# Squaring the attention weights of a two-layer transformer block on GpSimd alone instead of on VectorE and GpSimd together

### What does this kernel compute?

```python
def _shepards_mha(Q, K, V):
    q2 = jnp.sum(Q * Q, axis=-1, keepdims=True)
    k2 = jnp.sum(K * K, axis=-1, keepdims=True)
    sq = q2 + jnp.swapaxes(k2, -1, -2) - 2.0 * jnp.einsum('bhqd,bhkd->bhqk', Q, K)
    dist = jnp.sqrt(jnp.maximum(sq, 0.0))
    W = (SHEP_EPS + dist) ** (-SHEP_P)                 # SHEP_EPS = 1e-4, SHEP_P = 2
    W = W / (SHEP_EPS + jnp.sum(W, axis=-1, keepdims=True))
    return jnp.einsum('bhqk,bhkd->bhqd', W, V)
...
x = L0_attn_X
xn = _layernorm(x, axis=-1)
s = _L0_attn_ref(xn, ...)                              # _shepards_mha, 2048 x 2048 weights per head
g = _silu(_L0_ffn_ref(xn, ...))                        # relu(h)**2 between two ternary matrices
x = x + s * g
...                                                    # layer one: cosine attention, another feed-forward
return x
```

### What does the change do?

GpSimd squares all 2048 columns of both units of a pair in one instruction, and VectorE squares only four pairs among the last seven, after all guards. The product with the values follows 17 units behind the scores instead of 16, and waits for the one engine that squared its pair. VectorE's order becomes all guards with the work beside them. Batches are 4, 8, 41 times 12, and 8 units instead of 4, 42 times 12, and 4.

```diff
-    LAG_PV = 16
-    AHEAD = 4
-    POOL_SQ = 1152
-    sizes = [4] + [BATCH] * ((TOTAL - 8) // BATCH) + [4]
+    LAG_PV = 17
+    sizes = [4, 8] + [BATCH] * ((TOTAL - 20) // BATCH) + [8]
...
+    dve_squares = range(TOTAL - 14, TOTAL, 4)
+    pool_squares = [g for g in range(0, TOTAL, 2) if g not in dve_squares]
...
-                pe.wait_ge(s_wd, g // 2 + 1)
-                pe.wait_ge(s_wp, g // 2 + 1)
+                pair = g - g % 2
+                if pair in dve_squares:
+                    pe.wait_ge(s_wd, dve_squares.index(pair) + 1)
+                else:
+                    pe.wait_ge(s_wp, pool_squares.index(pair) + 1)
...
             def squares(g):
                 dve.wait_ge(s_sg, g + 2)
-                part = lane(g, 2)[:, :, POOL_SQ:T]
-                nc.vector.tensor_tensor(part, part, part, ALU.mult).then_inc(s_wd, 1)
+                nc.vector.tensor_tensor(lane(g, 2), lane(g, 2), lane(g, 2), ALU.mult).then_inc(s_wd, 1)
...
-            def guards(first, last):
-                for g in range(first, min(last, TOTAL)):
-                    guard(g)
-                    beside(g)
-
-            guards(0, starts[1] + 1)
-            for i in range(NB):
-                done = starts[i + 1] + 1
-                for p, g in enumerate(range(starts[i], starts[i + 1], 2)):
-                    squares(g)
-                    if 1 <= p <= AHEAD:
-                        guards(done, done + 1)
-                        done += 1
-                if i + 1 < NB:
-                    guards(done, starts[i + 2] + 1)
+            for g in range(TOTAL):
+                guard(g)
+                beside(g)
+            for g in dve_squares:
+                squares(g)
             for g in range(TOTAL, TOTAL + KT + 6):
                 beside(g)
 
         @block.gpsimd
         def _(pool):
-            for g in range(0, TOTAL, 2):
+            for g in pool_squares:
                 pool.wait_ge(s_sg, g + 2)
-                part = lane(g, 2)[:, :, 0:POOL_SQ]
-                nc.gpsimd.tensor_tensor(part, part, part, ALU.mult).then_inc(s_wp, 1)
+                nc.gpsimd.tensor_tensor(lane(g, 2), lane(g, 2), lane(g, 2), ALU.mult).then_inc(s_wp, 1)
```

### Where does the old version spend its time?

The page is one execution under the profiler, slowest core; times in us unless marked ns, Lnnn a source line. Parts: engine busy times, 40 slices in busy tenths (PEclk is TensorE's granted clock), DMA queues, the critical chain, the costliest instruction groups (busy, mean ns, idle before and its releaser), DMA issues. The chain is left out here.

```text
span 7376.2 us, 50889 instructions
## 1 busy us (share of the span) xinstructions
PE 4072.6 (55%) x17072; PEld 1364.0 (18%) x17072; DVE 6674.0 (90%) x6188; ACT 6220.0 (84%) x2171; POOL 3912.4 (53%) x1134
## 2 busy tenths in 40 slices
PE   6666666666666665744545445444454545444455
PEld 3211211121111113311111111111111111111112
DVE  7788888888888886699999999999999999999997
ACT  3577777777777774489999999999999999999997
POOL 0255555555555552045566555665556655566554
PEclk8777777777777777856656655566565656666656
DMA  4200100010010003400000000000000000000002
GB/s 152 71 18 16 23 16 18 16 23 16 18 22 17 18 16 113 140 13 8 14 8 11 11 7 15 8 11 11 7 15 7 14 8 14 8 14 8 8 12 94
DMA packets 448860, 192.01 MB, mean 26 GB/s; under 512 B 348038, under 2 KB 429849, under 8 KB 446698
## 3 DMA queue, kind: packets, MB, share of 16 engines
q1 hardware_dynamic: 448618, 188.89, 10.2%
HBM read 112.52 MB, written 76.28 MB: 26 GB/s over the span
## 5 line engine op out<-in xcount | busy, mean ns | idle before, releaser
L1306 POOL TENSOR_TENSOR work<-work 128x1776 f32<-128x1776 f32 (+3 forms) x696 | 2149.0, 3088 | 55.3
L965 POOL TENSOR_TENSOR work<-work 128x2304 f32<-128x2304 f32 x256 | 1464.5, 5751 | 1146.0 <-ACT work L863 1146.0
L1098 PE MATMUL psS<-q_stack,k_stack 96*128 96x512 bf16 x2048 | 1030.5, 605 | 1766.6 <-DVE work L1214 1702.0
L858 ACT ACTIVATE work<-work 128x4096 f32<-128x4096 f32 x256 | 922.6, 3616 | 653.9 <-DVE work L873 653.4
L1303 POOL TENSOR_SCALAR work<-work 128x1776 f32<-128x1776 f32 (+2 forms) x174 | 290.8, 1671 | 1969.4 <-ACT work L1188 1962.1
L873 DVE TENSOR_SCALAR work<-psS 128x1024 f32<-128x1024 f32 x1024 | 1196.5, 1212 | 122.9 <-PE psS L777 122.8
L777 PE MATMUL psS<-q_stack,k_stack 102*128 102x512 bf16 x2048 | 715.9, 449 | 960.3 <-DVE work L873 919.1
L1209 DVE TENSOR_SCALAR work<-psS 128x1024 f32<-128x1024 f32 x1024 | 1204.4, 1217 | 40.9 <-PE psS L1098 16.3
L1214 DVE TENSOR_TENSOR work<-psS,work 128x1024 f32<-128x1024 f32 x1024 | 1199.5, 1212 | 0.0
L1220 DVE SCALAR_TENSOR_TENSOR work<-work 128x2048 f32<-128x2048 f32 x512 | 1138.9, 2282 | 30.1 <-ACT work L1184 30.1
L879 DVE TENSOR_TENSOR work<-work 128x1792 f32<-128x1792 f32 x256 | 875.4, 3420 | 295.2 <-ACT work L863 295.1
(11 more groups left out here) (139 smaller groups left out, 3594.0 us busy)
## 6 DMA issues: line engine op xcount, KB each, us to landing
qk_parts<-work SPq DMA_DIRECT2D x64, 384.0 KB, 3.3
q_stack<-qk_parts SPq DMA_DIRECT2D x384, 64.0 KB, 2.4
k_stack<-qk_parts SPq DMA_DIRECT2D x384, 64.0 KB, 2.3
xT_store<-work SPq DMA_DIRECT2D x2, 4096.0 KB, 15.2
v_store<-work SPq DMA_DIRECT2D x16, 512.0 KB, 3.5
v_tile<-v_store SPq DMA_DIRECT2D x64, 128.0 KB, 2.8
ffn_in<-xT_store SPq DMA_DIRECT2D x64, 128.0 KB, 2.8
y_store<-ffn_out SPq DMA_DIRECT2D x64, 128.0 KB, 2.4
```

Of the source, the lines that this page charges most:

```text
L858: nc.scalar.activation(lane(g, 2), lane(g, 2), ACT.Ln, scale=1.0 / (SHEP_EPS * SHEP_EPS))\
L965: nc.gpsimd.tensor_tensor(part, part, part, ALU.mult).then_inc(s_wp, 1)
L1098: last = nc.tensor.matmul(m.psS[half][:, q * 512:(q + 1) * 512], m.k_stack[b][0:ROWS, kt * P:(kt + 1) * P], m.q_stack[b][0:ROWS, c:c + 512 ...
L1306: nc.gpsimd.tensor_tensor(part, part, part, ALU.mult).then_inc(s_pp, 1)
```

### How fast was the old version?

| | |
|---|---|
| median of 3 runs | 7380.81 us (7377.25 to 7380.9) |
| profiled execution | 7377.96 us, span 7376.2 us |
| busy over the span | PE 55%, DVE 90%, ACT 84%, POOL 53% |
| granted TensorE clock, mean | 0.681 of full speed |

### Did it help?

Run time went down by 8.9%.

The changed kernel takes 6725.76 us (median of 4 runs, 6724.67 to 6727.72) against 7380.85 us for the kernel before, run beside it (7377.25 to 7381.51). The ratio is 0.9114, with a 95% interval of 0.9098 to 0.9129: 655 us less.

The account below looks back on a forecast made before the run. ScalarE was taken to bound the first attention stage at 46.4 us a batch, 1 us of allowance included. Gaining 14.2 us times 42 batches, about 596 us, less some 10 for ramp and tail, gave 6795 us, range 6720 to 6940.

Parts of the forecast that it names:

- ScalarE waits for VectorE's guards, 15.3 us a batch, and this is what can be won.: First attention stage: of 60.6 us a batch, ScalarE idles 15.3 us, nearly all behind VectorE's guards; its own work is 45.3.
- GpSimd's 5.74 us hold waiting for VectorE.: GpSimd's square of 2304 columns: 4.20 us is work, 1.60 us waiting, as the two engines' squares exclude each other.
- the rival: GpSimd's squares: 5.74 us for 2304 columns is its own rate; batch 61.2 us, kernel 7405 us; no separate chance given.
- A pair on GpSimd alone costs 7.45 us, a batch 44.7 us.: GpSimd squaring all 4096 columns of a pair: 1.82 ns a column, about 7.45 us a pair, 44.7 us a batch.
- The ring frees its lanes in time.: The ring's lanes in the first attention stage come free for ScalarE's next batch with about 10 us to spare.
- ScalarE becomes the limit with GpSimd close behind.: First attention stage after the change: ScalarE's 45.3 us a batch limits, GpSimd's 44.7 us just under it.
- A batch of 46.4 us: 45.3 of ScalarE's work, 1 us for jitter, waits and the clock, rounded up.: First attention stage's batch: ScalarE's work plus 1 us for jitter, two-operand VectorE waits and half-clock TensorE; gain 14.2 us.
- 10 us for ramp and tail: Ramp and tail of the first attention stage give back some 10 us of the about 596 us gain.
- the milder miss: TensorE at its low clock, or the ring, holds the batch near 50 us, kernel about 6940 us; no separate chance given.

### Why was the prediction right?

**The main cause.** Before the change, a batch of twelve units took 60.6 us although ScalarE had only 45 us of work in it, because ScalarE waited for VectorE's guards. VectorE was late for two reasons: it squared 1792 columns of each pair while GpSimd squared the other 2304, and its order put the guards behind the squares. The two squares exclude each other, because VectorE's reads two inputs from SBUF. With VectorE's square replaced by a sum over the same columns, which has one SBUF input, GpSimd's square fell from 5.74 to 4.04 us, VectorE's instruction from 3.40 to 2.01 us, and the kernel from 7378.5 to 7037.8 us. The changed kernel has GpSimd do 252 of the 256 squares, and the other four come after all guards. ScalarE's idle time before the logarithm fell from 653.9 to 13.7 us over the stage. That is 640 of the 655 us.

**How the gain divides**, by kernels that undo the old arrangement step by step:

| kernel | us | step |
|---|---|---|
| before | 7378.5 | |
| VectorE sums its 1792 columns instead of squaring them | 7037.8 | -340.7: no exclusion |
| VectorE sums 64 columns a pair, GpSimd squares 4032 | 6886.6 | -151.2: less work on VectorE |
| the changed kernel | 6725.8 | -160.8: mainly, guards no longer behind the squares |

ScalarE's idle time before the logarithm goes down with it, from 653.9 to 320.3, 170.2 and 13.7 us over the stage. The two kernels in the middle were run once each; the runs of the kernel before lie within 5 us of each other, those of the changed kernel within 3 us. The experiments compare to the kernel before at 7378.5 us in their own runs; the changed kernel had 7380.9 us beside it, which leaves 2 us open. The last step is not the order alone: it also takes away VectorE's small sums, gives GpSimd the last 64 columns (6.93 to 7.03 us a square) and moves the lag and the batches. That the order is what counts in it is read from ScalarE's waiting and not shown by a run of its own. The division holds for this order of the steps. The steps can't be taken one at a time in any order: with 64 columns a pair squared by VectorE, the rest by GpSimd, and nothing else changed, the kernel took 7628.5 us, 250 us more than before. In the batch looked at, the first of VectorE's squares took 0.23 us; the other five ended in step with GpSimd's of 6.88 us and took 3.56 to 4.67 us, nearly all of it waiting. The lag and the batch sizes, put back as they were before in the changed kernel, gave 6725.0 us, no difference.

The Trainium skill, page "SBUF — State Buffer", section "Who interferes with whom", says that a VectorE instruction with two SBUF inputs contends with a GpSimd instruction that reads SBUF. The Trainium skill, same page, section "SBUF: two separate sides", says that whichever of the two starts first keeps the ports that they share for its whole instruction, and the other is blocked. The traces agree: in the kernel in which VectorE sums 64 columns a pair, its product of 256 columns with an input from PSUM took 0.36 us and the next one, with both in SBUF, 7.06 us, beside GpSimd squares of 6.93 us on average.

**Step by step.**

- *ScalarE waits for VectorE's guards, 15.3 us a batch, and this is what can be won.* Right. The batch now takes 44.93 us, 15.7 us less than 60.6; over 42 batches that is 659 us. The reason given for the wait, that VectorE's squares take up its time, was only part of it: with these squares all but gone and the old order kept, the kernel took 6886.6 us, 161 us more than the changed one. The forecast did not price the order. It lost nothing by that, because it took the guards' whole lateness as gone.
- *GpSimd's 5.74 us hold waiting for VectorE.* Right, though read from a single row: one square took 4.20 us where the next took 5.80. With a sum in the place of VectorE's square it took 4.04 us. So the rival, in which 5.74 us are GpSimd's own rate and the kernel ends at 7405 us, is refuted.
- *A pair on GpSimd alone costs 7.45 us, a batch 44.7 us.* Right in kind and 6% too high: 7.02 us and 42.1 us, or 1.71 ns a column. The 4.20 us used for it were a little above what the square takes undisturbed.
- *The ring frees its lanes in time.* Right: ScalarE waits 0.4 us for guards in 1500 us. TensorE now waits for GpSimd's squares (191 us) and VectorE for TensorE's scores (338 us), both off the limit. How large the slack is, 10 us by the forecast, was not measured.
- *ScalarE becomes the limit with GpSimd close behind.* Right: GpSimd idles 3 us a batch.
- *A batch of 46.4 us: 45.3 of ScalarE's work, 1 us for jitter, waits and the clock, rounded up.* This term was mis-sized. None of the allowance was used, and ScalarE's work is 44.9 us, since logarithms issued back to back take 21.15 us for six (3.53 each) and not 3.62. 1.5 us times 42 batches is 62 of the 69 us by which the forecast of 6795 was too high. Of the 10 us for ramp and tail some 5 were given back: ScalarE's last sigmoid of the stage ended 660 us earlier than before, but its next instruction came 42.6 us behind that instead of 37.8.

The waits allowed for do occur. The product of 256 columns with both inputs in SBUF, the last step of a head's output, 0.91 us on average before, takes 5.17 us after, 129 us in 25 times. It costs nothing, because VectorE has that time now: it waited 338 us for TensorE in the same 1500 us. Nor did TensorE's low clock hold a batch near 50 us, the milder miss that the forecast named. Before, TensorE stood still once a batch, for 12.64 us in the one shown, behind VectorE's wait for the first sigmoid and its first squares, and the granted clock around its next matmuls was 0.50 of full speed, 1.2 GHz (two rows of the kernel before: the timeline of TensorE, and the busy times of a stretch, whose columns are PE, PEld, DVE, ACT, POOL, then granted clock, DMA share, GB/s):

```profile
1537.63 2.17 PE L777 MATMUL psS<-q_stack,k_stack 102*128 102x512 bf16 x4 [12.64 <-DVE work L873]
```

```profile
1534.50:1540.30 5.80, 2.57 (x8) 0.46 (x12) 5.80 (x5) 5.80 (x3) 5.80 (x3) 0.50 0.00 0
```

After, the longest wait of TensorE's matmuls for another engine in 1500 us is 4.9 us, and the mean granted clock of the stage rose from 0.78 to 0.89 (the same columns, the kernel before and then the kernel after).

```profile
500.00:2500.00 2000.00, 1273.12 (x6048) 382.78 (x6048) 1689.14 (x1239) 1493.61 (x462) 1127.97 (x199) 0.78 0.10 19
```

```profile
500.00:2000.00 1500.00, 1168.71 (x6119) 396.61 (x6112) 1157.89 (x1053) 1498.08 (x469) 1399.14 (x202) 0.89 0.14 25
```

The second row also shows the new limit: ScalarE is busy for 1498 of 1500 us, so in this stage only less work on ScalarE can shorten a batch further, and by some 3 us at most before GpSimd's 42.1 us of squares are the limit.

### What carries over to other kernels?

Before VectorE and GpSimd split an elementwise job in which VectorE reads two inputs from SBUF, count on the two excluding each other; a sum with one SBUF input ran beside GpSimd here without a wait. Look in the timeline for an instruction whose duration jumps between two values while its shape stays the same, and take the shorter one as the price without the other engine. The size of the piece left on the other engine doesn't save it, since a piece of 64 columns mostly waited some 4 us here for GpSimd's square of 6.88. What counts for the end is how late the last such piece leaves the work that the limiting engine waits for. And where the limiting engine's own work is read from the profile and the rest has slack, an allowance on top of it should be small.

### What did the runs show of the hardware that was not expected?

- A VectorE instruction of 64 columns with both inputs in SBUF took 0.22 us at best, 4.08 us at the median and 6.94 us at most beside GpSimd's squares, while one with a single SBUF input over the same columns took 0.22 us among the same squares, and one over 1792 columns 2.00 to 2.02 us every time.
- The cost wasn't shared evenly. With 64 columns squared on VectorE, GpSimd's square took 6.92 us on average, against 6.93 beside the sum, and VectorE did the waiting; with 1792 columns both were stretched, GpSimd from 4.04 to 5.74 and VectorE from 2.02, its shortest square, to 3.40 us.
- GpSimd's time for this in-place square is nearly proportional to its columns: 4.04 us for 2304, 6.92 for 4032, 7.03 for 4096.
